# One pipeline of 32 attention tiles with the MLP and the routing inside it

**Profiler page.** One profiled execution on the slowest core, in us unless ns is written; L12 is line 12 of the kernel. 1 busy time (PEld: TensorE's weight loads), 2 busy tenths in 40 slices (PEclk: granted clock), 3 DMA queues, 4 the chain that ended last, 5 costly groups with the idle time before them and its releaser, 6 DMA issues.

```text
span 1158.4 us, 21632 instructions
## 1 busy us (share of the span) xinstructions
PE 1050.1 (91%) x6903; PEld 803.0 (69%) x6903; DVE 860.1 (74%) x2866; ACT 619.2 (53%) x1080; POOL 509.6 (44%) x520
## 2 busy tenths in 40 slices
PE   4999998967799998969999969998989998999998
PEld 2556665644456666659988969997976666766776
DVE  4988887687888886678765435878785988979743
ACT  2556654434456664535544434554537666756775
POOL 0000000000577777006777777777736777771000
PEclk9999999988899999979999988999989999989999
DMA  9999300000011112415666656775654555454231
GB/s 268 317 283 304 136 1 1 1 1 1 31 49 54 53 53 64 92 55 186 221 196 207 223 195 193 222 219 180 211 172 169 194 185 168 146 209 172 120 134 71
DMA packets 106148, 166.70 MB, mean 144 GB/s; under 512 B 13663, under 2 KB 64855, under 8 KB 101401
## 3 DMA queue, kind: packets, MB, share of 16 engines
q1 hardware_dynamic: 89534, 131.79, 34.8%
q0 software_dynamic: 16512, 33.59, 9.5%
HBM read 95.86 MB, written 69.47 MB: 143 GB/s over the span
## 4 chain that ended last, share of the span: by engine, by line
PE 67%; DVE 22%; issue 4%; ACT 3%; DMA 2%; POOL 0%; SPq 0%; DVEq 0%; ACTq 0%
PE PS L1987 8%; PE PS L727 6%; PE PS L2006 6%; PE PS L715 6%; PE PS L1831 5%; PE PS L1821 4%; PE PS L1798 4%; PE PS L1814 4%; PE PS L1793 4%; PE PS L1979 3%; PE PS L1996 3%; PE PS L1806 2%; PE PS L1891 2%; DVE sb_A L552 2%; PE PS L1884 2%
## 5 line engine op out<-in xcount | busy, mean ns | idle before, releaser
L958 POOL DMA_INDIRECT sorted_rows<-sb_XR,sb_POS x256 | 248.6, 971 | 437.3 <-PE PS L1806 298.0
L977 POOL DMA_INDIRECT sb_Y<-sorted_out,sb_POS x256 | 258.5, 1010 | 101.7 <-issue 65.2
L727 PEld LDWEIGHTS PS<-sb_RT,sb_A 128*128 128x128 f32 x1024 | 132.5, 192 | 76.3 <-issue 45.8
L727 PE MATMUL PS<-sb_RT,sb_A 128*128 128x128 f32 x1024 | 137.8, 278 | 8.1 <-DVE sb_A L552 7.9
L1987 PE MATMUL PS<-sb_WGU,sb_A 128*128 x768 | 133.5, 317 | 0.0
L1690 DVE TENSOR_TENSOR sb_A<-PS,sb_A 128x512 f32<-128x512 f32 x96 | 66.3, 691 | 75.2 <-PE PS L2006 72.6
L552 DVE SCALAR_TENSOR_TENSOR sb_A<-sb_A,sb_RW 128x512 f32<-128x512 f32 x124 | 85.1, 689 | 46.2 <-ACT sb_A L403 44.3
L2006 PE MATMUL PS<-sb_RW,sb_A 88*128 x768 | 105.4, 281 | 13.9 <-DVE sb_A L1690 13.8
L1987 PEld LDWEIGHTS PS<-sb_WGU,sb_A 128*128 128x128 f32 x768 | 117.9, 193 | 0.0
L715 PE MATMUL PS<-sb_WGU,sb_RT 128*128 128x512 f32 x224 | 116.2, 600 | 0.0
L403 ACT ACTIVATE sb_A<-sb_A 128x512 f32<-128x512 f32 x128 | 91.6, 716 | 41.3 <-DVE sb_A L552 41.3
(11 more groups left out here) (327 smaller groups left out, 1913.5 us busy)
## 6 DMA issues: line engine op xcount, KB each, us to landing
sb_RW<-routing SPq DMA_DIRECT2D x31, 1024.0 KB, 5.1
sorted_rows<-sb_RT SPq DMA_DIRECT2D x2, 12288.0 KB, 77.6
sb_A<-sorted_rows SPq DMA_DIRECT2D x96, 256.0 KB
sorted_out<-sb_A SPq DMA_DIRECT2D x96, 256.0 KB
sb_WGU<-in_wgu SPq DMA_DIRECT2D x1, 5664.0 KB, 61.9
sorted_rows<-sb_XR,sb_POS POOLq DMA_INDIRECT x256
sb_Y<-sorted_out,sb_POS POOLq DMA_INDIRECT x256
sb_RW<-in_wd SPq DMA_DIRECT2D x1, 2816.0 KB
```

The lines of the kernel that those rows point to most:

```text
L727: ins = mm(PS[:, 4 + g % 2, t * D:(t + 1) * D], SX[k % 4][:, t * P:(t + 1) * P], W2E[:, e, :], start=False, stop=(e == E1 - 1 and t == G - 1))
L958: pool.indirect_dma_start(out=xs[c], in_=XR[:, t, :], in_offset=None, out_offset=bass.IndirectOffsetOnAxis(ap=POS[:, b * TOPK + k:b * TOPK ...
L977: pool.indirect_dma_start(out=GBUF[r][:, k * D:(k + 1) * D], out_offset=None, in_=ys[c], in_offset=bass.IndirectOffsetOnAxis(ap=POS[:, b * ...
```

**Old kernel.**

| what | value |
|---|---|
| time, median of 3 | 1161.14 us (1159.4 to 1162.58) |
| the profiled execution's own time | 1160.4 us |
| its span | 1158.4 us |
| TensorE (PE) busy | 1050.1 us, 91% |
| VectorE (DVE) busy | 860.1 us, 74% |
| ScalarE (ACT) busy | 619.2 us, 53% |
| GpSimd (POOL) busy | 509.6 us, 44% |
| mean granted clock of PE | 0.962 |
| chain that ended last | PE 67%, DVE 22%, issue 4%, ACT 3%, DMA 2% |

**Task.**

```python
# layer 0, attention (no softmax): 16 heads of 64
q, k, v = heads(ln(ln_x) @ wq), heads(ln(ctx) @ wk), heads(ln(ctx) @ wv)
attn = einsum('bhqd,bhkd->bhqk', l2norm(q), l2norm(k))
y = ln_x + (attn @ v) @ wo + bo
x = x + tanh(g_xattn[0]) * (y + gelu(ln2(y) @ w1 + b1) @ w2 + b2)      # hidden width 512
# layer 0, experts: 8 of 64 experts per token (from 4 of 8 groups), inner width 88
rw = route(ln_x @ gate_w.T, gate_bias)           # sigmoid scores, top 8, normalised
routed = sum_e rw[:, e] * (silu(ln_x @ Wg[e].T) * (ln_x @ Wu[e].T)) @ Wd[e].T
shared = (silu(ln_x @ Sg.T) * (ln_x @ Su.T)) @ Sd.T                    # inner width 176
x = x + tanh(g_ffn[0]) * (routed + shared)
# layer 1: attention with sigmoid scores, then 16 dense-evaluated experts with a top-4 gate
```

**Modification.** The two attention stages become one loop over 32 tiles. The MLP of group g and the routing steps are spread over the tiles b = 4g+4 to 4g+7, in fixed places of each engine's order, through PSUM bank 7; the last group follows after the loop. ScalarE now normalises the attention inputs (`z`), and its order in a tile is fixed as normalisation, query transposes, query squares, query roots, p, key squares, g. VectorE's tile loses the normalisation and the separate residual, and the value rows take two operations where they took three. The attention output moves from bank 7 to a part of bank 0. The scatter of chunk 0 starts in two halves and is paced by tiles 20 to 31. All eight groups of the shared expert now run beside the experts of chunk 0 (before: four there and four between the attention stages), in four steps with three wide products where there were four. The loads of chunk 1's first expert steps are issued ahead of the last stores of chunk 0. The second routing choice of chunk 1 and its bookkeeping move further into the expert steps.

```diff
-                    sp.wait_ge(p_sc[i], 16 * TOPK * (TC // 2) * (c + 1))
-
-                def load(i, r):
+                def scattered(c):
+                    for i in range(GC):
+                        sp.wait_ge(p_sc[i], 16 * TOPK * G * (c + 1))
+
+                def load(i, r, c=c):
                     sp.dma_start(XB[r][:, :, :], rows_of(xs[c], i)).then_inc(e_ld[r], 16)
 
                 def store(i, r):
@@ -859,14 +875,13 @@
                     sp.dma_start(rows_of(ys[c], i), YB[r % 2][:, :, :]).then_inc(e_st[r % 2], 16)
 
                 if c == 0:
+                    scattered(0)
                     sp.wait_ge(m_x, B // G + 1)
+                    for i in range(4):
+                        load(i, i)
                 else:
                     sp.dma_start(CT, a["ctxT"][:, 0:G * NC_CTX]).then_inc(l_ct, 16)
                     sp.dma_start(CG[:, :, :], a["ctx"][:, 0:G, :]).then_inc(l_cg, 16)
-                for i in range(4):
-                    if c:
-                        sp.wait_ge(e_a, a_sig(0, SS - 6 + i))
-                    load(i, i)
 
...
                 for i in range(SS - 7, SS):
+                    if c == 0 and i - SS + 7 < 4:
+                        if i == SS - 7:
+                            scattered(1)
+                        sp.wait_ge(e_a, a_sig(0, i + 1))
+                        load(i - SS + 7, i - SS + 7, 1)
                     store(i, i)
...
             def scatter(c):
-                pool.wait_ge(t_rw, c + 1)
+                pool.wait_ge(t_rw, 2 * c + 1)
                 pool.wait_ge(zeroed, 16 * CHUNKS)
                 lo, _ = chunk_tiles(c)
                 for t in range(TC):
                     b = lo + t
 
-                    if c and t == 2 * G:
-                        pool.wait_ge(t_rw, CHUNKS + 1)
-                    if t == 1 + 2 * G * c:
+                    if t == 2 * G:
+                        pool.wait_ge(t_rw, 2 * c + 2)
+                    if t == 2 * G + 1:
                         pool.wait_ge(t_te, c + 1)
                         pool.dma_start(te_d[c].rearrange("(p k) -> p k", k=2),
                                        TE[0:SLOTS // 2, c, :]).then_inc(t_ted, 16)
-                    if t == 3 + 2 * G * c:
+                    if t == 2 * G + 3:
                         pool.wait_ge(t_ted, 16 * (c + 1))
                         pool.dma_start(TER[0:1, c * SLOTS:(c + 1) * SLOTS], te_d[c:c + 1, :]).then_inc(t_ter, 16)
                     for k in range(TOPK):
-                        if c == 0:
-                            attention_pace(b + TC, k)
+                        if c == 0 and t + 20 < B:
+                            attention_pace(t + 20, k)
                         pool.indirect_dma_start(
                             out=xs[c], in_=XR[:, t, :], in_offset=None,
                             out_offset=bass.IndirectOffsetOnAxis(ap=POS[:, b * TOPK + k:b * TOPK + k + 1], axis=0),
...
+            def z(b):
+                act.wait_ge(a_st, 1 + sum(b >= i for i in (G, 2 * G, TC, TC + 2 * G)))
+                if b == 1:
+                    act.wait_ge(a_t, 1)
+                if b >= 2:
+                    act.wait_ge(a_k, b - 1)
+                nc.scalar.activation(ZTQ[:], X[:, b, :], ACT.Identity, scale=row_stat(b, 2), bias=shift(b, 0))
+                nc.scalar.activation(ZC, CTX[:, b, :], ACT.Identity, scale=row_stat(b, 1, NC_CTX, 1),
+                                     bias=shift(b, 1, NC_CTX)).then_inc(a_z, 1)
+
...
+            def gelu(g, n, b):
+                act.wait_ge(m_h, g * 4 + (n + 1))
+                if n == 0 and g:
+                    act.wait_ge(m_o, g)
+                nc.scalar.activation((HT7 if g == LAST else HT)[:, n, :], bank(b), ACT.Gelu,
+                                     bias=VEC[:, V_B1 + n:V_B1 + n + 1]).then_inc(m_he, 1)
...
+            def front():
+                z(0)
+                z(1)
+                qk_in(0)
+                q_sq(0)
+                k_sq(0)
+                qk_in(1)
+                roots(0, 0)
+                for i in range(4):
+                    if i == 2:
+                        roots(0, 1)
+                    act.wait_ge(wh_mm, i + 1)
+                    nc.scalar.activation(AW[:, 2048 + 512 * i:2560 + 512 * i], bank(5 + i % 3),
+                                         ACT.Copy).then_inc(wh_ok, 1)
+                for b in range(B):
+                    g, r = window(b)
+                    has = g >= 0
+                    if b + 2 < B:
+                        z(b + 2)
+                    if has and r == 2:
+                        gelu(g, 0, 7)
+                    if has and r == 3:
+                        gelu(g, 2, 7)
+                    if b + 1 < B:
+                        q_sq(b + 1)
+                    if b in (9, 13, 17, 21, 29):
+                        rows_out(g - 1, 7)
+                    if has and r == 2:
+                        gelu(g, 1, 7)
+                    if has and r == 3:
+                        gelu(g, 3, 7)
+                    if b + 1 < B:
+                        roots(b + 1, 0)
+                    if b + 1 < B:
+                        k_sq(b + 1)
+                    if has and r == 1:
+                        z_out(g, 7)
+                    if b in (14, 22, 30):
+                        scores((b - 14) // 8)
+                    if b == 18:
+                        ranks_out(0, 0)
+                    if b == 26:
+                        rows_out(4, 7)
+                    if b == 18:
+                        total_out(0, 0, PS[:, 0, 384:384 + E])
+                    if b == 25:
+                        total_out(0, 1, PS[:, 0, 384:384 + E])
+                    if b + 2 < B:
+                    if b + 1 < B:
+                        roots(b + 1, 1)
+                    if b == 24:
+                        ranks_out(0, 1)
+                z_out(LAST, 0)
+                for n in range(4):
+                    gelu(LAST, n, 1 + n)
+                rows_out(6, 6)
+                ranks_out(1, 0)
+                total_out(1, 0, bank(6)[:, 0:E])
...
+            def vn(b):
+                S.step(v.scalar_tensor_tensor(VN, CTX[:, b, :], row_stat(b, 0, NC_CTX, 1), ROWS[k, R_LN1G:R_LN1G + D],
+                                              ALU.subtract, ALU.mult))
+                v.scalar_tensor_tensor(VN, VN, row_stat(b, 1, NC_CTX, 1), ROWS[k, R_LN1B:R_LN1B + D], ALU.mult,
+                                       ALU.add).then_inc(a_vn, 1)
...
+            def y(b):
+                dve.wait_ge(a_o, b + 1)
+                v.scalar_tensor_tensor(Y[:, b, :], X[:, b, :], row_stat(b, 1), PS[:, 0, 256:256 + D], ALU.mult,
+                                       ALU.add).then_inc(a_oe, 1)
+                dve.wait_ge(a_oe, b + 1)
+                v.scalar_tensor_tensor(Y[:, b, :], Y[:, b, :], shift(b, 2), ROWS[:, R_BO:R_BO + D], ALU.add,
+                                       ALU.add).then_inc(a_y, 1)
+                dve.wait_ge(a_y, b + 2)
+                bn(Y, BS, ([y_slot(b // G) + b % G], [b]))
...
+            def front():
+                dve.wait_ge(ld_rows, 16)
+                vn(0)
+                query_squares(0)
+                queries(0)
+                key_squares(0)
+                keys(0)
+                dve.wait_ge(ld_x[0], 32)
+                stats_of(slice(G, 2 * G))
+                attention_stats(0, slice(G, 2 * G))
+                for b in range(B):
+                    g, r = window(b)
+                    has = g >= 0
+                    if b + 1 < B:
+                        query_squares(b + 1)
+                    if b:
+                    if b < 2:
+                        stats_of(slice((b + 2) * G, (b + 3) * G))
+                    if b == 2:
+                        attention_stats(0, slice(2 * G, TC))
+                    if has and r == 1:
+                        z2(g)
+                    if b in (15, 16, 17):
+                        choose(0, 0, range(3 * b - 45, 3 * b - 42))
+                    if b == 23:
+                        choose(0, 1, range(0, 4))
+                    if b == 24:
+                        choose(0, 1, range(4, 9))
+                    if b == 19:
+                        counts_a(0)
+                        positions_of(0)
+                    if b == 20:
+                        rows_of_positions(0, 0, 2 * G)
+                    if b == 26:
+                        counts_b(0, 0)
+                        counts_b(0, 1)
+                    if b == 29:
+                        table_of_both(0, 0)
+                        table_of_both(0, 1)
+                    if b == 30:
+                        chosen_scores(0)
+                    if b == 31:
+                        choose(1, 0, range(0, 3))
+                    if b + 1 < B:
+                        queries(b + 1)
+                        dve.wait_ge(a_p, b + 1)
+                        vn(b + 1)
+                        key_squares(b + 1)
+                    if has and r == 0:
```

(229 more changed lines are left out.)

764 lines of the change are left out of this document (231 added, 533 removed).

**Outcome.** The kernel now needs 2.4% more time.

The changed kernel takes 1189.26 us (median of 4 runs, 1187.39 to 1191.03) against 1161.57 us before (also 4 runs, 1159.4 to 1162.58): ratio 1.0241, 95% interval 1.0215 to 1.0266. It is 28 us slower. The profiled execution spans 1188.8 us, 30.4 us more than the one before.

A forecast was written before the change was run, and what follows sets the result against it. Attention was taken as bound by TensorE, with gains only in waits between its stages. First expert product 26 us sooner, less 14 shared expert, 3 bookkeeping, 2 held stores, the 8.46 us hole closing: net minus 11 to 16, 1146 us, range 1112 to 1172.

The forecast's parts named there:

- The first expert product at 498 us: Start of chunk 0's experts: loop ends at 450 us, 42 us of scatter and a load follow; 26 us gained against 524.5.
- the sum of 425: Attention loop without stalls: start and slow first tiles 35 us, 32 tiles of 10 us, seven MLP and routing groups about 10 us.
- Plus 14 us for the shared expert: Beside chunk 0's experts: eight shared groups take 35 us where four cost 21, so 14 us are given back.
- The 3 us for choice and bookkeeping: In the expert steps: second routing choice and bookkeeping moved there add 3 us.
- The hole between the chunks: Between the experts of chunks 0 and 1: the 8.46 us hole closes.
- counted 2 us: After the hole closes: chunk 1's scatter, 160 us long and started later, holds the stores, counted as 2 us.
- Nothing changes in layer 1: Layer 1: its time was claimed to stay unchanged.
- Stalls in the loop: Attention loop: 25 us added for serial use of bank 7 and ScalarE's 1.28 us function changes.
- The forecast's own way to a slower kernel: MLP tiles in the loop: in-order waits add 3 us each, 63 us over 21 tiles, kernel 1185 us; slower given 0.22.

**Why the prediction was wrong.**

Forecast was 1146 us (1112 to 1172), the sum of terms that add up to 15.5 us less than before; measured was 1189.26. Two steps failed. The attention loop was to end at 450 us, with 25 us of stalls, and the first expert product to come 26 us sooner than before; the loop ended at 469.7 us, and the product, behind a scatter that follows the loop, came 1.8 us later than before. And the work beside chunk 0's experts was mis-sized: the shared expert cost 26 us more instead of 14, and the 8.46 us gained between the chunks never reached the end.

**The main cause.** GpSimd's gather of chunk 0's expert results, with which layer 1 begins, starts at 721.5 us instead of 691.0, and the kernel ends 467 us after that start in both executions. The first expert product comes no sooner (520.9 us, 519.2 before), and from it to the gather pass 200.6 us instead of 171.8: 28.8 of the 30.5 us arise there. Two things hold that stage at this length side by side: TensorE has the shared expert of eight groups to do beside chunk 0's experts instead of four, and the scatter of chunk 1 ends at 700.9 us, with the last seven steps' stores behind it in the sync queue. With four groups of the shared expert left out the kernel took 1191.2 us, with chunk 1's row numbers worked out earlier (scatter ended at 679.5 us) 1189.5, and only with both 1168.7.

**The first expert product at 498 us: wrong by the stalls in the loop.** The forecast let the loop end at 450 us, with 34 DMAs of chunk 0's scatter left then (42 us) and a load behind them. The attention loop did take the MLP in, but it ended at 469.7 us: 45 us above the sum of 425, where 25 were allowed for (TensorE was idle for 41 us between 35 and 470 us). What follows held: 34 scatter DMAs were left, the scatter ended at 513.9 us and the first product came 7 us behind it; from 470 to 521 us TensorE was busy for 17 us only. With four shared groups left out and the row numbers earlier, the loop of the profiled execution ended at 462.9 us, and the scatter and the first product came 7 us sooner with it (506.9 and 514.0 us).

What the forecast did not ask is whether the scatter has to follow the loop. It waited 35 us for attention tiles, up to the last one, and from 431 to 440 us for the slot table, which VectorE works out at tile 29 of its order, with 56 DMAs of 1.26 us behind that wait. Without the pacing and with the table sent later the scatter ended at 483.3 us, the first product came at 494.8 and the kernel took 1167.0 us. So the forecast's time for the first product was to be had, by another order on GpSimd. Even so that kernel was no faster than the one before (1159.9 us beside it).

The forecast also read the first product of before as 524.5 us from a list of the chain's long pieces; it was 519.2, so 498 would have been a gain of 21 us, not 26.

**Plus 14 us for the shared expert: too small.** A group before cost 20.08 us per five steps less five steps of 2.97, so 5.2 us; a group after costs 17.72 us per four steps less four of 2.97, so 5.8. Eight of these are 46.7 us, four of the others 20.9: plus 26 us. The term that was mis-sized is a group's down products, taken at 1.79 us: they take 3.14 us, since their weights have 128 and 48 rows in turn where they had 88 and 88. That is 8 times 1.35, 11 us; with the 48 filled up to 128 by zeros, and chunk 1's row numbers worked out earlier, the kernel took 1177.3 us, against 1189.5 with the row numbers earlier alone. The 3 us for choice and bookkeeping were right: of the stage's 200.6 us, 48 steps of 2.97 and the 46.7 leave 11.3; the same sum before leaves 8.3.

The Trainium skill, page TensorEngine Tiling (Array Packing), section Tiling Modes, says that changing the tiling mode drains TensorE, and lists 64-row modes beside 128 rows. The trace names no modes, but its numbers agree: 0.41 us a product with 128 and 48 rows in turn, 0.22 with 128 throughout, and no loss between 88 and 128 rows or among 64 rows in a row (0.11 to 0.12 us an instruction).

**The hole between the chunks: closed, and worth nothing.** The 8.46 us of TensorE's wait did go. But beside the expert steps of chunk 1 VectorE adds up the rows of chunk 0's gather, one tile every three steps in its fixed order, and that gather takes 161 us in both executions, longer than the 48 steps need (143 us at 2.97). An earlier first load does not move the gather; a later last store does. The forecast saw that the late scatter would hold the stores, and counted 2 us. In the changed kernel, where the products are as late, VectorE waited 1.8 us for a held store; what the forecast missed is that the order sets a bound of its own, so that less work on TensorE gains nothing. With four shared groups left out the queue waited 22.5 us for the scatter; with the stores put back ahead of the loads as well the gather began at 700.4 instead of 720.4 us, and the kernel took 1170.7 instead of 1191.2 us.

**Nothing changes in layer 1: right** as counted from the gather. What was missing is that GpSimd's scatter of chunk 1 and gather of chunk 0 (256 DMAs of 1.25 us, 320 us) had hardly any slack before, from 523 to 852 us: about 4 us, 2.3 of them ahead of the gather. GpSimd's share of 0% in the chain of the kernel before hid that, because TensorE was a hair later. Ahead of the second gather GpSimd was idle for 22.0 us before and 23.3 us after.

**Stalls in the loop: right in kind.** They came to 45 us where 25 were allowed for. The forecast's own way to a slower kernel, 63 us of them and 1185 us in all, was right in direction; that it came close to the measured time is partly luck, since the loop ended 20 us late and the rest was lost beside the experts. ScalarE does reload a function table, as forecast: 29 loads of 1.283 us between 140 and 470 us, in front of Gelu, of the roots and of Sigmoid. VectorE waits for the roots 30.2 us there, up to 5.4 us at a time. ScalarE's groups of the kernel after from 140 to 470 us (busy us, mean ns, idle before), and VectorE's wait in the same stretch (us in total, times, longest):

```profile
L1046 ACT ACT_TABLE_LOAD x14 | 18.0, 1283 | 0.2
...
L1065 ACT ACT_TABLE_LOAD x12 | 15.4, 1283 | 0.2
...
L1078 ACT ACT_TABLE_LOAD x3 | 3.8, 1283 | 0.5 <-DVE sb_NSC L1545 0.5
```

```profile
DVE sb_RN L1308 <- ACT sb_RN L1046: 30.2, 18, 5.4
```

The Trainium skill, page ScalarE activation tables: per-element evaluation and per-set limits, section What a function is on this engine, puts functions of different sets one load of 1283 ns apart; the trace agrees to the nanosecond. How much of the 45 us these loads make, and how much VectorE's expert choice between the tiles, was not tried.

**What to carry to other kernels.**

Where several engines run chains that meet at one point, read how far each is from that point, not only which came last: two chains 2.3 us apart mean that what one alone gains beyond that is lost, and that a delay on either is paid almost in full. Before work is moved beside another stage, ask which engine's queue holds what the next stage starts from, and put nothing into that queue that waits for a slower engine. When the split of a product is changed to save one product, time the pieces that follow each other: weights of 128 and 48 rows in turn cost more here than the padding of the 48 to 128, while 88 beside 128 cost nothing.

**What the runs showed of the hardware.**

Sixteen matmul instructions (eight float32 products of 128 columns) with weights of 128 and 48 rows in turn took 3.14 us; with 128 rows throughout, the added ones zero, 1.79 us, as with 88 rows throughout in the kernel before. Instructions on 88 rows next to others on 128 rows lost nothing at the change (0.11 us each).

A change of ScalarE's function table took 1.283 us in each of 29 cases; the next function started 0.012 us behind it where its input was ready.

One indirect DMA of GpSimd, 128 rows of 512 B, took 0.94 to 0.96 us in about five cases of six, in scatter and gather alike, and up to 2.5 us in others; 0.30 us passed until the next. A chunk's 128 took 161 to 166 us where nothing made GpSimd wait, except for the second gather: 173 to 175 us, with about 40 of its DMAs above 1 us. Why those are longer stays open.
